# Value product and scores side by side, and the test for all-zero score rows made from folded row sums

**Profiler page.** How to read it: one execution, slowest core, us unless ns; L and a number is a source line. 1 busy time by engine, 2 the same in 40 slices (tenths; PEclk the granted TensorE clock), 3 DMA queues, 4 the chain that set the end, 5 groups by cost and what they waited for, 6 DMA issues and landing times.

```text
span 1922.6 us, 52786 instructions
## 1 busy us (share of the span) xinstructions
PE 1863.3 (97%) x17968; PEld 1608.2 (84%) x17968; DVE 1687.0 (88%) x2564; ACT 1326.9 (69%) x5259; POOL 537.0 (28%) x776
## 2 busy tenths in 40 slices
PE   7899999999999999999999999999999999999996
PEld 6788888888888888888888888888888888888885
DVE  5889988988988899889889889988898998899885
ACT  4666776776677677667767766776776677677665
POOL 1232222233222223323222332322232232223221
PEclk9999999999999999999999999999999999999998
DMA  4344443444444344444434434443443444344431
GB/s 140 81 117 112 111 118 108 111 116 110 111 112 117 108 112 115 110 112 111 117 108 111 115 111 112 112 116 108 112 115 110 112 112 116 109 111 116 111 93 39
DMA packets 153439, 211.32 MB, mean 110 GB/s; under 512 B 38208, under 2 KB 54592, under 8 KB 153408
## 3 DMA queue, kind: packets, MB, share of 16 engines
q1 hardware_dynamic: 153408, 210.92, 39.7%
HBM read 46.14 MB, written 33.55 MB: 41 GB/s over the span
## 4 chain that ended last, share of the span: by engine, by line
PE 38%; DVE 38%; issue 15%; ACT 5%; POOL 1%; DVEq 1%; DMA 1%; SPq 0%; POOLq 0%
DVE a L667 13%; PE bank_a L309 7%; DVE negmax L674 7%; PE bank_a L311 6%; PE bank_a L310 6%; PE bank_o L356 5%; DVE absmax L679 5%; DVE y L625 3%; DVE blocks L654 3%; DVE h_lo L611 3%; PE quad L327 2%; ACT pr L521 2%; ACT o_hi L515 2%; PE bank_b L309 2%; PE bank_b L311 2%
## 5 line engine op out<-in xcount | busy, mean ns | idle before, releaser
L489 ACT ACTIVATE pr<-a,negmax 128x128 f32<-128x128 f32 x2048 | 792.9, 390 | 12.7 <-DVE negmax L674 8.3
L790 POOL TENSOR_TENSOR pr<-pr,inv_live 128x512 f32<-128x512 f32 x384 | 394.4, 1041 | 1124.8 <-DVE inv_live L641 1124.8
L654 DVE STREAM_TRANSPOSE blocks<-pr 128x1024 f32<-128x1024 f32 x250 | 310.6, 1242 | 93.1 <-ACT pr L521 92.2
L489 ACT ACTIVATION_READ_ACCUMULATOR pr<-a,negmax 128x1 f32 x2048 | 387.2, 189 | 0.0
L498 ACT COPY qk<-bank_b 128x512 f32<-128x512 f32 x128 | 75.2, 588 | 391.8 <-PE bank_b L311 391.8
L667 DVE SCALAR_TENSOR_TENSOR a<-quad,adj 128x512 f32<-128x512 f32 x512 | 327.3, 680 | 0.1
L674 DVE TENSOR_REDUCE negmax<-a 128x8 f32<-128x1024 f32 x256 | 312.4, 1220 | 8.8
L679 DVE TENSOR_REDUCE absmax<-a 128x8 f32<-128x1024 f32 x256 | 309.8, 1210 | 0.3 <-issue 0.3
L309 PE MATMUL bank_c<-w_hi_v,h_hi 128*128 128x512 f32 x512 | 212.4, 415 | 0.0
L521 ACT ACTIVATE pr<-pr,inv_live 128x128 f32<-128x128 f32 x512 | 164.1, 391 | 69.1 <-DVE inv_live L641 69.1
L309 PE MATMUL bank_a<-w_hi_o,o_hi 128*128 128x512 f32 x512 | 202.4, 395 | 4.6 <-DVE o_lo L618 4.6
(11 more groups left out here) (67 smaller groups left out, 4150.9 us busy)
## 6 DMA issues: line engine op xcount, KB each, us to landing
prT<-blocks SPq DMA_DIRECT2D x2000, 64.0 KB, 2.0
xs<-in_x SPq DMA_DIRECT2D x128, 256.0 KB, 2.8
out<-y SPq DMA_DIRECT2D x128, 256.0 KB, 2.1
adjs<-in_adj SPq DMA_DIRECT2D x128, 64.0 KB, 2.4
pr<-in_L_gnn_Wq SPq DMA_DIRECT2D x1, 1024.0 KB, 7.0
a<-in_L_gnn_Wk SPq DMA_DIRECT2D x1, 1024.0 KB, 9.3
blocks<-in_L_gnn_Wv SPq DMA_DIRECT2D x1, 1024.0 KB, 11.4
prT<-in_L_gnn_Wo SPq DMA_DIRECT2D x1, 1024.0 KB, 9.4
```

Of the source, the lines that this page charges most:

```text
L489: last = nc.scalar.activation(pr[:, i, :], a[:, i, :], ACT.Exp, bias=negmax[:, b.parity, i:i + 1], scale=1.0, accum_out=sums[:, b.parity, ...
L654: nc.vector.transpose(blocks[b.parity][:, :, heads, :].rearrange("p j h q -> p h j q"), pr[:, heads, :].rearrange("p h (j m) -> p h j m", ...
L790: nc.gpsimd.tensor_tensor(pr[:, heads, :], pr[:, heads, :], inv_live[:, b.parity, heads].unsqueeze(2).to_broadcast([P, KC, N]), ALU.mult). ...
```

**Timings so far.**

| what | value |
|---|---|
| median of 3 runs | 1925.71 us (1925.57 to 1929.84) |
| span of the profiled execution | 1922.6 us |
| TensorE, PE busy | 1863.3 us (97%) |
| VectorE, DVE busy | 1687.0 us (88%) |
| ScalarE, ACT busy | 1326.9 us (69%) |
| GpSimd, POOL busy | 537.0 us (28%) |
| DVE maximum L674, 256 of them | 1220 ns each |
| DVE absolute maximum L679, 256 of them | 1210 ns each |
| start of the second turning of blocks in two successive steps | 974.99 and 989.67 us |
| PE waiting for h_lo from 100 to 1800 us | 23.0 us, 58 times |

**Task.**

```python
def layer(x, spatial_encoding, edge_encoding, Wq, Wk, Wv, Wo):
    q = split_heads(x @ Wq.T)
    k = split_heads(x @ Wk.T)
    v = split_heads(x @ Wv.T)
    bias = (spatial_encoding + edge_encoding)[:, None]
    a = jnp.einsum('bhnd,bhmd->bhnm', q, k) * scale + bias
    row_nonzero = jnp.any(a != 0, axis=-1, keepdims=True)
    a = jnp.where(row_nonzero, a, -jnp.inf)
    p = jax.nn.softmax(a, axis=-1)
    p = jnp.where(jnp.isnan(p), 0.0, p)
    o = jnp.einsum('bhnm,bhmd->bhnd', p, v)
    o = o.transpose(0, 2, 1, 3).reshape(B, N, D)
    return o @ Wo.T
# x: (128, 128, 512), adj: (128, 128, 128), float32
h = jnp.maximum(_layernorm(x, axis=-1), 0.0)
return x + layer(h, adj, adj, Wq, Wk, Wv, Wo)
```

**Change tried.** TensorE's step began with half of the scores; it now begins with the output product of batch t-1, then all scores of t+1, the value product of t+3 and the first chunk for q and k; the transposed input, the second chunk and the output rows follow. On VectorE the second turning of blocks of batch t goes behind the first biased maximum of t+1, and the residual addition is made a step later. The absolute maxima are gone: GpSimd folds each row of 128 scores to 32 sums, VectorE adds these up and takes the minimum of that sum and of the negated maximum, and a row counts as alive where this is not zero. SyncE stores a step later and ahead of the sixteen copies, and ScalarE's order changes with the products. The weights are loaded in the order v, q, k, o. Blank lines and the declarations of semaphores are cut.

```diff
--- before.py
+++ after.py
...
@@ -116,7 +93,7 @@
     with ctx:
-        W_NAMES = ("q", "k", "v", "o")
+        W_NAMES = ("v", "q", "k", "o")
         w_hi = [sb(f"w_hi_{n}", [P, KC, D], F32R) for n in W_NAMES]
         w_lo = [sb(f"w_lo_{n}", [P, KC, D], F32R) for n in W_NAMES]
@@ -140,7 +117,10 @@
         blocks = [sb(f"blocks{i}", [P, Q, HEADS, BLK]) for i in range(2)]
         prT = [sb(f"prT{i}", [P, Q, HEADS, BLK]) for i in range(2)]
         negmax = sb("negmax", [P, 2, HEADS])
-        absmax = sb("absmax", [P, 2, HEADS])
+        rowsum = sb("rowsum", [P, 2, HEADS])
+        alive = sb("alive", [P, 2, HEADS])
+        fold = sb("fold", [P, HEADS, N // 2])
+        fold2 = sb("fold2", [P, HEADS, N // 4])
         sums = sb("sums", [P, 2, HEADS])
         inv = sb("inv", [P, HEADS])
         inv_live = sb("inv_live", [P, 2, HEADS])
@@ -161,9 +141,9 @@
         bank_b = ctx.enter_context(nc.psum_tensor("bank_b", [P, D], F32))
         bank_c = ctx.enter_context(nc.psum_tensor("bank_c", [P, D], F32))
         bank_o = ctx.enter_context(nc.psum_tensor("bank_o", [P, KC, N], F32))
-        bank_t = bank_b[:].rearrange("p (c n) -> p c n", c=KC)
-        pT_banks = [bank_t, bank_c[:].rearrange("p (c n) -> p c n", c=KC)]
+        bank_t = bank_c[:].rearrange("p (c n) -> p c n", c=KC)
+        pT_banks = [bank_b[:].rearrange("p (c n) -> p c n", c=KC), bank_t]
         w_in = [sem(f"w_in{i}") for i in range(4)]
         w_high = sem("w_high")
...
@@ -252,11 +235,11 @@
             load_x(Batch(0, 0))
             load_x(Batch(0, 1))
-            load_weight(0, wqT)
-            load_weight(1, wkT)
+            load_weight(0, wvT)
+            load_weight(1, wqT)
+            load_weight(2, wkT)
             load_x(Batch(0, 2))
             load_x(Batch(0, 3))
-            load_weight(2, wvT)
             for n in range(BODY):
                 load_adj(Batch(0, n))
             load_weight(3, woT)
@@ -270,6 +253,12 @@
                 load_adj(Batch(0, n))
             def step(t, halves):
+                u = t - 2
+                if u.within(B):
+                    store(u)
+                    b = u + 2 * BODY
+                    if b.within(B):
+                        load_x(b, halves)
                 if t.within(B):
                     sp.wait_ge(blocks_turned, t.count(2, 2))
@@ -279,12 +268,6 @@
                         sp.dma_start(prT[t.parity][BLK * j:BLK * j + BLK, i, :, :],
                                      blocks[t.parity][BLK * i:BLK * i + BLK, j, :, :]
                                      ).then_inc(blocks_moved[t.parity], 16)
-                u = t - 1
-                if u.within(B):
-                    store(u)
-                    b = u + 2 * BODY
-                    if b.within(B):
-                        load_x(b, halves)
                 b = t + (BODY + 2)
                 if t.within(B) and b.within(B):
...
@@ -311,23 +295,19 @@
                     last = pe.matmul(dst, lo_l(k), hi_r(k), start=False, stop=(k == KC - 1))
                 return last
-            def scores(b, chunks):
-                if 0 in chunks:
-                    pe.wait_ge(qk_saved, b.of_pair.count(2, 4))
-                if 0 in chunks and (b - 1).within(B):
+            def scores(b):
+                pe.wait_ge(qk_saved, b.of_pair.count(2, 4))
+                if (b - 1).within(B):
                     pe.wait_ge(biased, b.count(4))
                 tok = slice(b.parity * N, b.parity * N + N)
-                for c in chunks:
+                for c in range(KC):
                     for r in range(R):
                         rows = slice(HD * r, HD * r + HD)
                         last = pe.matmul(quad[r][:, c, :], qk[rows, b.pair_parity, c, 0, tok],
                                          qk[rows, b.pair_parity, c, 1, tok], start=True, stop=True)
-                if KC - 1 in chunks:
-                    last.then_inc(scores_ready, 1)
+                last.then_inc(scores_ready, 1)
             def qk_chunk(b, half, bank):
                 c = 2 * b.parity + half
@@ -336,11 +316,17 @@
                 for i in range(2):
                     if half == 0 and not (b - 1).within(B):
-                        pe.wait_ge(w_low, i + 1)
+                        pe.wait_ge(w_low, i + 2)
                     last = product3(bank[:, i * PAIR:(i + 1) * PAIR],
-                                    lambda k: w_hi[i][:, k, cols], lambda k: w_lo[i][:, k, cols],
+                                    lambda k: w_hi[1 + i][:, k, cols], lambda k: w_lo[1 + i][:, k, cols],
                                     lambda k: hi[:, k, :], lambda k: lo[:, k, :])
                 last.then_inc(qk_ready, 1)
+            def values(b):
+                hi, lo = h_hi[b.pair_parity], h_lo[b.pair_parity]
+                tok = slice(b.parity * N, b.parity * N + N)
+                product3(bank_c[:], lambda k: hi[:, k, tok], lambda k: lo[:, k, tok],
+                         lambda k: w_hi[0][:, k, :], lambda k: w_lo[0][:, k, :]).then_inc(v_ready, 1)
             def transposed_output(u):
                 if u.drained(B) is None:
@@ -362,44 +348,32 @@
                          lambda k: w_hi[3][:, k, :], lambda k: w_lo[3][:, k, :]).then_inc(rows_ready, 1)
             def step(t, _):
-                b = t + 1
-                if b.within(B):
-                    scores(b, range(KC // 2))
                 u = t - 1
-                b = t + 3
-                if b.within(B):
-                    pe.wait_ge(hT_low, b.of_pair.count(1, 2))
-                    if (u - 1).within(B):
-                        pe.wait_ge(y_done, u.count(1))
-                    elif (b - 1).within(B):
-                        pe.wait_ge(qk_saved, b.count(2, -1))
-                    qk_chunk(b, 0, bank_a)
                 if u.within(B):
                     transposed_output(u)
                 b = t + 1
                 if b.within(B):
-                    scores(b, range(KC // 2, KC))
+                    scores(b)
                 b = t + 3
                 if b.within(B):
-                    if (t + LEAD - 1).within(B):
-                        pe.wait_ge(hT_low, t.count(1, LEAD))
+                    if not (b - 1).within(B):
+                        pe.wait_ge(w_low, 1)
+                    if (b + 1).within(B):
+                        pe.wait_ge(hT_low, b.count(1, 2))
+                    else:
+                        pe.wait_ge(v_saved, b.count(1))
+                    values(b)
+                    if (t - 2).within(B):
+                        pe.wait_ge(y_done, t.count(1, -1))
                     elif (b - 1).within(B):
-                        pe.wait_ge(qk_saved, b.count(2))
-                    qk_chunk(b, 1, bank_b)
-                if u.within(B):
-                    if not (u - 1).within(B):
-                        pe.wait_ge(w_low, 4)
-                    pe.wait_ge(oT_low, u.count(1, 1))
-                    pe.wait_ge(qk_saved, (t + 3).count(2, 1))
-                    output_rows(u)
+                        pe.wait_ge(qk_saved, b.count(2, -1))
+                    qk_chunk(b, 0, bank_a)
                 b = t + LEAD
                 if b.within(B):
                     if not (b - 1).within(B):
@@ -408,7 +382,7 @@
                     pe.wait_ge(h_normed, b.count(1, 1))
                     if (t + 3).within(B):
-                        pe.wait_ge(qk_saved, (t + 3).count(2, 2))
+                        pe.wait_ge(v_saved, (t + 3).count(1, 1))
                     elif (b - 1).within(B):
                         pe.wait_ge(hT_low, b.count(1))
@@ -419,14 +393,17 @@
                 if b.within(B):
                     if (b - 1).within(B):
-                        pe.wait_ge(v_saved, b.count(1))
-                    else:
-                        pe.wait_ge(w_low, 3)
-                    hi, lo = h_hi[b.pair_parity], h_lo[b.pair_parity]
-                    tok = slice(b.parity * N, b.parity * N + N)
-                    product3(bank_c[:], lambda k: hi[:, k, tok], lambda k: lo[:, k, tok],
-                             lambda k: w_hi[2][:, k, :], lambda k: w_lo[2][:, k, :]).then_inc(v_ready, 1)
+                        pe.wait_ge(qk_saved, b.count(2))
+                    qk_chunk(b, 1, bank_b)
+                if u.within(B):
+                    if not (u - 1).within(B):
+                        pe.wait_ge(w_low, 4)
+                    pe.wait_ge(oT_low, u.count(1, 1))
+                    pe.wait_ge(qk_saved, (t + 3).count(2, 1))
+                    output_rows(u)
             def transpose_probabilities(t):
                 for r in range(R):
@@ -450,7 +427,7 @@
             def drain(t):
                 if t.drained(B) == 0:
-                    scores(t + 1, range(KC))
+                    scores(t + 1)
                 transpose_probabilities(t)
                 if t.drained(B) == 0:
                     transposed_output(t - 1)
@@ -460,7 +437,7 @@
                     output_rows(t - 1)
                 transposed_output(t)
```

(165 more changed lines are left out.)

**Effect.** New time over old: 1.248, so slower.

The changed kernel takes 2404.88 us (median of 4 runs, 2398.21 to 2407.09), the kernel before 1926.41 us on the same chips: a ratio of 1.248, with a 95% interval of 1.246 to 1.250.

What follows compares the result with a forecast made beforehand. A new loop through output product, scores, maximum, turning and copies was taken to bound the step: 3.0 us more over 125 steps adds 375 us, to 2,300; the lower clock adds 75; predicted 2,370 us, range 2,260 to 2,540.

Steps and rivals of the forecast that it cites:

- The size of the loop: From one output product to the next, through scores, maximum, turning and copies: 17.7 us, so a step grows by 3.0 us.
- The clock: TensorE idling some 3 us each step: a lower clock in part of the steps adds 0.6 us on average, 75 us.
- the 14.7 that the forecast subtracts: The step of the kernel before, 14.7 us, of which TensorE's products were taken to fill about 14.5.
- What was put down as gain: Dropped maxima on VectorE buy TensorE little; joined scores and the h_lo wait would be worth up to 0.4 us a step.

**Why the prediction was right.**

**The main cause.** The new order closes a loop: output product of batch t-1, scores of t+1, first biased maximum, second turning of blocks of batch t, sixteen copies, output product of batch t. One turn takes 17.46 us with TensorE at full clock, against a step of 14.62 us before, and every step waits for it. Two changes to the loop alone show it. With the turning put back ahead of the maximum, the kernel took 2075.9 us instead of 2404.9. With twelve copies instead of sixteen it took 1991.5 us. Each is one run, but the changed kernel's four runs lie within 9 us. Both also restore most of what the clock had cost, so they show loop and clock together; the point on the clock separates them.

**The size of the loop.** Forecast was 17.7 us a step, from an output product of 1.0, scores 1.4, biasing and maximum 2.45, turning 1.25, copies 11.4 and handovers 0.2. Measured: 1.01, 1.24 with the handover, 2.46, 1.26 and 11.49, together 17.46. The excess of the forecast, 0.24 us a step or 30 us in all, lay in the scores and the handovers, 1.6 us against 1.24: the two halves in one go take 1.1 us instead of twice 0.66.

**The clock.** Forecast was that TensorE, idle some 3 us in one piece, would run at a lower clock in part of the steps, at 0.6 us a step on average. It idles 2.3 to 3.4 us a step. In 18 of 22 consecutive steps the output product or the scores after it were slowed; the granted clock over the whole run was 0.915. At full clock the output product took 1.08 us and the scores 1.17, at the lower one up to 1.94 and 2.09. With twelve matmuls put into the idle stretch the clock stayed at 1.00, the step was 17.57 us and the time 2289.6 us: 115 us less, or 0.92 us a step. This term was the one sized too low, by 0.3 us a step or 40 us. The forecast missed by only 35 us partly by luck, since 30 of these 40 us are offset by the loop that was sized too high. The rest of the 35 us is small: a step before took 14.62 us and not the 14.7 that the forecast subtracts (10 us), its sum is 2,376 before rounding, and the last 9 us are below what these step figures resolve. The Trainium skill, in the page TensorE: Matmul & The Clock Gate, section HAM oscillation, describes a kernel whose TensorE waits for a DMA in every tile and starts each one on the half clock; the trace here agrees in kind, with the clock low after most of the waits (18 of 22 steps) but not after all.

**What was put down as gain.** The forecast gave the folds little value, since TensorE set the step and VectorE had slack. With the absolute maxima restored and all else as changed, the time was 2408.3 us, no different from 2404.9 by these runs. This held also where TensorE was not the limit: with the loop opened, the kernel took 2023.7 us with the folds and 2024.9 with the maxima. Two maxima take 2.26 us of a VectorE step by their starts; the short sums and minima in their place take about 2.05 (0.95 for the first half of the heads, 1.11 for the second). The forecast had counted reductions of about 0.35 us; the sum took 0.42 us, and the minimum of 8 numbers, which it left out, another 0.66 beside a working GpSimd. GpSimd's first fold took 1.29 us and its second 0.74, 4.1 us a step instead of the 3.3 forecast. None of this shows in the time.

**What the forecast left open.** It named one loop. Behind it stood others, hidden as long as it was the longest. With the turning alone put back, ScalarE's copy of the output product ahead of the last quarter of the scaling closed a loop of 15.79 us. With that opened too, the step was still about 15.4 us and the time 5.0% over the kernel before. The chain of waits there runs through the late second chunk for q and k, which holds back ScalarE's last exponentials, and through a store and a load that stand 1.8 to 2.2 us long ahead of the copies, because that variant also put the residual behind the turning. VectorE's own order is nearly as long, and no run separated the two, so what holds that variant stays open. TensorE's own work did get shorter (14.1 us a step busy, 133.78 of 150 us at 15.79 us a step, against 14.4 before, 148.03 of 150 us at 14.62), but no order tried here could use it. Whether another order could was not tried.

**What to carry to other kernels.**

When work on a path through several engines is put in another order, follow the dependences of one step round to the next and add up the loop; where it passes a long run of serial DMA issues (here 11.5 us of 17.5), the few microseconds that remain are all that may stand in it. An instruction that starts a long transfer should not stand behind one that waits for the consumer of the previous transfer. If TensorE then idles a few microseconds in one piece, check the granted clock: the work right behind the wait lies in the loop, and slows it further.

**What the runs showed of the hardware that was not expected.**

Adding 2.8 us of useless matmuls to every step made the kernel 4.8% faster (2404.9 to 2289.6 us), since the granted clock stayed up. A wait of 1.6 to 1.7 us in each step left the clock at 1.00; with waits of 2.3 to 3.4 us it was low at the start of 18 of 22 steps. The length of the wait alone does not tell: after 3.33 us at 1073.33 us the output product and the scores ran at full clock, after 2.31 us at 1016.33 us both were slowed.

VectorE and GpSimd held each other up. The normalisation of a batch (`hn`, 128x512) took 541 ns before and 1208 ns after (medians from 900 to 1050 us), and GpSimd's doubling of the adjacency matrix next to it 400 and 572 ns (means of all). The two engines in the changed kernel, 960 to 1000 us (start us, duration us):

```profile
961.52 1.16 DVE L582 TENSOR_SCALAR hn<-xs,moments,rstd 128x512 f32 x1 [0.66 <-POOL rstd L801]
...
972.79 0.58 DVE L663 TENSOR_TENSOR alive<-rowsum,negmax 128x8 f32<-128x8 f32 x1
...
974.16 0.73 DVE L663 TENSOR_TENSOR alive<-rowsum,negmax 128x8 f32<-128x8 f32 x1
```

```profile
961.37 1.04 POOL L788 TENSOR_TENSOR pr<-pr,inv_live 128x512 f32<-128x512 f32 x1
...
972.61 0.74 POOL L779 TENSOR_TENSOR fold<-fold 128x256 f32<-128x256 f32 x1
...
973.84 2.04 POOL L788 TENSOR_TENSOR pr<-pr,inv_live 128x512 f32<-128x512 f32 x2 [0.49 <-DVE inv_live L619]
```

The first minimum ends at 973.37, the fold beside it at 973.35; the second ends at 974.89, when the first of two scalings of 1.02 us is over (974.86). Each minimum looks like an instruction that waits until GpSimd's is done, and the trace has the case without GpSimd too. While the pipeline drains, a minimum of the same shape starts 2.48 us after the end of GpSimd's last fold and ends before its next instruction, and it takes 0.17 us:

```profile
2374.22 0.17 DVE L663 TENSOR_TENSOR alive<-rowsum,negmax 128x8 f32<-128x8 f32 x1
2375.55 0.78 DVE L663 TENSOR_TENSOR alive<-rowsum,negmax 128x8 f32<-128x8 f32 x1
```

```profile
2371.01 0.73 POOL L779 TENSOR_TENSOR fold<-fold 128x256 f32<-128x256 f32 x1
2375.27 2.04 POOL L788 TENSOR_TENSOR pr<-pr,inv_live 128x512 f32<-128x512 f32 x2 [3.52 <-DVE inv_live L619]
```

The next one, beside a scaling again, takes 0.78. The normalisation is less clear: it ends only 0.27 us after the scaling beside it, half of the 0.55 us that it takes at the start of the run with no scaling beside it (5.47 us). The Trainium skill states as much, in the page SBUF — State Buffer, section Who interferes with whom: a VectorE instruction with two SBUF inputs, or in a 2-port mode, and a GpSimd instruction that reads SBUF exclude each other for the whole instruction. The times of the minimum agree with it; for the normalisation the trace shows the delay, but not that it stood still for all of the scaling.
